# Moving the gate projections of the later tokens from the first eight attention steps to the last eight

## The chip, the cores and the metric

The kernel runs on all 8 cores of one Trainium2 chip. Each core takes one of the 8 sequences of the batch, and the cores exchange nothing. The metric is device time of the slowest core in microseconds (us).

## The reference

Each sequence has 1024 tokens of width 512. With `xn = layernorm(x)`, in float32:

```
q, k, v = xn @ wq, xn @ wk, xn @ wv        # 32 query heads, 8 key/value heads of width 16
q, k    = rope(q), rope(k)
s       = softmax(causal(q k^T / 4)) v @ wo
g       = silu(xn @ (ffn_weight * scale)^T + bias)
out     = x + s * g
```

The products `xn @ (ffn_weight * scale)^T` are the gate projections. They depend on nothing but the normalised tokens, and `g` is needed only where an output tile is finished.

## The kernel before

**Tiles.** Tokens are cut into 8 tiles of 128 (0 to 3 are the first half, 4 to 7 the later tokens). Attention runs in 16 steps: steps 0 to 7 take the 8 key/value heads for the queries of the first half, steps 8 to 15 for those of the later half. A step has one slot for each key tile it can see: 4 slots in steps 0 to 7, all of them on the causal diagonal (512, 384, 256, 128 columns), and 8 in steps 8 to 15 (four of 512 columns ahead of the diagonal ones). That makes 96 slots; slots 0 to 31 are the first eight steps, slots 32 to 95 the last eight, and step 14 begins at slot 80.

**A slot on TensorE (PE).** Four score products `ST` (into `st`, called by `scores`), the sums `PV` of the slot two before (into `o_ps`, by `weigh`), a share of the row maxima of coming steps (`A`, products into `pp`, by `small`), and filling work. ScalarE (ACT) takes the exponentials, four instructions for each slot (line 1153); GpSimd (POOL) masks diagonal ones; VectorE (DVE) reads each `A` product with a maximum (line 920). The `A` work is spread by `A_RATE` evenly over slots 0 to 81 by its columns, 28 pieces in eight slots, whatever filling work lies there.

**Filling work.** `FILL` holds it, `spread(ops, first, last)` lays a list of chunks evenly over slots. A chunk is a quarter of a projection job, one float32 product of 512 columns given in four strips of 32 output rows (`strips`, line 715; a `V` chunk is the same amount in smaller pieces). Jobs: `K`, `E`, `O` (keys, even and odd query rows), `V`, `F` (gate projection of a tile), `W`, `WP`, `WF` (output projection). Before the change, slots 2 to 8 hold K, E and O of the later half, slots 9 to 31 hold 28 chunks: (E,1,1), (O,1,1), (V,1), and F of tiles 4 to 7. Slots 37 to 52 hold 16 chunks of W for tiles 0 to 3, one in each slot. Slots 54 to 79 hold none. WP begins in slot 81.

**What follows a finished F job.** DVE adds the bias one slot after its last chunk (kind `Y`, line 1007, from `pp` to `y_f`), ACT takes the tanh two slots after (`TANH`, line 1120), DVE forms the gate three slots after (`G`, line 1012). `Y` waits that the gate two tiles before has been formed, since `y_f` has two buffers. WP and WF read the gates.

**Banks.** `pp` has four PSUM banks. `place_banks` gives each job, `A` piece and transpose a bank by planned times; a job keeps its bank from its first chunk until its reader has emptied it.

**Order.** Every engine runs its own instructions in program order. PE's order is `PROLOGUE`, the slots, `TAIL`. The side work of ACT, DVE, POOL and SyncE (SP, which issues the transfers) hangs on slot numbers: `EVAC` of E, O and V jobs on ACT, `ROPE` and `SPLIT` of the last query rows on POOL, `STORE` of them on SP.

Of the kernel before, what the change touches and what calls it, by code (L numbers as in the profile page):

```python
# [31 lines left out]
KV, R = 8, 4  # L32
NC = D // P
NT = S // P
HALF = S // 2
HT = NT // 2
# [7 lines left out]
STEPS = 2 * KV  # L44
# [11 lines left out]
FIRST = [min(z for z, q in enumerate(QUADS) if q[0] == s) for s in range(STEPS)] + [len(QUADS)]  # L56
# [50 lines left out]
def projection(jobs):  # L107
    return [("C", job, c) for job in jobs for c in range(NC)]
# [27 lines left out]
def spread(ops, first, last):  # L136
    for i, o in enumerate(ops):
        FILL[first + i * (last - first) // len(ops)].append(o)
# [3 lines left out]
Q_DONE = 9  # L142
W_FIRST = FIRST[KV] + 5
W_LAST = FIRST[KV] + 22
WHOLE = NT - 1
TAIL_FROM = 1
TAIL_MID = 1
# [2 lines left out]
for t in range(HT, NT):  # L150
    FILL[0].append(("T", t))
spread(projection([("K", 1), ("E", 1, 0), ("O", 1, 0)]), K1_FIRST, Q_DONE)
spread(projection([("E", 1, 1), ("O", 1, 1), ("V", 1)] + [("F", t) for t in range(HT, NT)]), Q_DONE, FIRST[KV])
spread(projection([("W", t) for t in range(HT)]), W_FIRST, W_LAST)


_early = [("C", ("WP", t), c) for t in (HT, HT + 1) for c in range(NC - 2)]
spread(_early, WP_EARLY, WP_FIRST)
spread([("C", ("WP", t), NC - 2) for t in (HT, HT + 1)]
       + [("C", ("WP", t), c) for t in range(HT + 2, WHOLE) for c in range(NC - 1)]  # L160
       + [("C", ("WF", WHOLE), c) for c in range(TAIL_FROM)], WP_FIRST, NZ)

# [42 lines left out]
POOL_FINAL = (HT, HT + 1)  # L205
_whole = [("C", ("WF", WHOLE), c) for c in range(NC - 1)][TAIL_FROM:]
TAIL = ([("PV", NZ - 2)] + _whole[:TAIL_MID] + [("PV", NZ - 1)] + _whole[TAIL_MID:]
# [99 lines left out]
for s in range(STEPS - 1):  # L307
    DVE_SIDE[O_SLOT[s] + 1] += [("DT", s), ("R", s)]
    POOL_SIDE[O_SLOT[s] + MUL_SLOT].append(("MUL", s))
    if s % 2:  # L310
        DVE_SIDE[O_SLOT[s] + BT_SLOT].append(("BT", s // 2))
for kind, tiles in (("W", range(HT)), ("WP", range(HT, WHOLE))):
    for t in tiles:
# [21 lines left out]
def build(nc, x, wqk, wv, wo, wf, wscale, wbias, rope_q, rope_k, edge_q, edge_k, out):  # L335
    with ExitStack() as ctx:
# [239 lines left out]
        def transfer(eng, name):  # L576
# [80 lines left out]
            elif kind == "OUT":  # L657
# [3 lines left out]
                elif n in POOL_FINAL:  # L661
                    eng.wait_ge(added, WHOLE + 1 + POOL_FINAL.index(n))
                else:
# [245 lines left out]
        def _(dve):  # L909
# [156 lines left out]
            for t in range(HT, NT):  # L1066
                if t not in POOL_FINAL:

                    if t < WHOLE:
                        dve.wait_ge(added, t + 1)  # L1070
# [247 lines left out]
```

## Time and profile before

| | |
|---|---|
| time, 3 runs | 328.48, 329.72, 330.74 us; median 329.72 |
| the profiled execution | 328.72 us |
| its slowest core | core 2, span 326.9 us |
| spans of the 8 cores | 322.7 to 326.9 us |
| granted TensorE clock | 0.995 (core 2) to 1.000 |
| busy on core 2 | PE 310.5, DVE 251.1, ACT 197.2, POOL 127.1 us |

The profiled time is 1.8 us more than the span of its slowest core. Busy shares are means over stages with different limits, and a PE shown busy is not PE at its peak, since pipelined products overlap. So the kernel is read slot by slot: a slot begins on the time line where its first exponential begins.

### The profile page before, as it was taken

Reading aid. Unit: us, or ns where it says so; the run is one execution under the profiler, and the core shown is the slowest. Engines: PE = TensorE matmul, PEld = TensorE weight load, DVE = VectorE, ACT = ScalarE, POOL = GpSimd, SP = SyncE. Lnnn points to the kernel's source line nnn. Section 1 sums busy time; section 2 is a strip of 40 time slices with the busy share of each in tenths; the row PEclk is TensorE's granted clock in tenths of the full one; section 3 lists DMA queues with packets and bytes.
Section 4 is the critical chain, followed back from the end, with each engine's and each line's share of the span. In section 5 each row is a group of like instructions: output and inputs, shape, how many; then the busy total and the mean of one; then the engine's idle time right before and its main releaser. Section 6 shows DMA issues by size and latency. Waiting matters only on the chain.

```text
span 326.9 us, 13576 instructions; the slowest of 8 cores (322.7 to 326.9 us)
## 1 busy us (share of the span) xinstructions
PE 310.5 (95%) x5943; PEld 181.3 (55%) x5943; DVE 251.1 (77%) x457; ACT 197.2 (60%) x436; POOL 127.1 (39%) x200
## 2 busy tenths in 40 slices
PE   6899998899999699999999999999999999999993
PEld 6866455576657566544545555555555555534440
DVE  4578978568898568999998868869999999921135
ACT  2113225454677447666685765766878788798950
POOL 5202976357476855532212223214121221224243
PEclk9999999999999979999999999999999999999999
DMA  7985685651031920610301002002010100000003
GB/s 196 304 265 144 155 180 119 145 133 57 4 92 24 206 37 3 188 62 5 82 4 53 35 2 85 35 4 85 2 55 3 56 3 4 4 4 2 2 2 128
DMA packets 15472, 24.26 MB, mean 74 GB/s; under 512 B 3358, under 2 KB 9366, under 8 KB 15190
## 3 DMA queue, kind: packets, MB, share of 16 engines
q1 hardware_dynamic: 14454, 22.22, 25.9%
q10 hardware_dynamic: 960, 1.18, 1.2%
q8 instruction: 47, 0.77, 1.0%
q14 instruction: 11, 0.09, 0.1%
HBM read 17.16 MB, written 6.03 MB: 71 GB/s over the span
## 4 chain that ended last, share of the span: by engine, by line
PE 81%; DVE 6%; ACT 4%; issue 3%; DMA 3%; SPq 1%; POOL 0%; DVEq 0%; ACTq 0%
PE pp L715 26%; PE st L715 19%; PE o_ps L888 16%; PE pp L820 7%; PE pp L720 6%; DVE mp L920 3%; ACT probs L1153 3%; PE pp L761 2%; DMA w_qk<-wqk 2%; PE pp L825 2%; PE pp L883 1%; DMA q_stack<-m_rows 1%; PE o_ps L883 1%; PE pp L843 1%; SPq L668 1%
## 5 line engine op out<-in xcount | busy, mean ns | idle before, releaser
L1153 ACT ACTIVATE probs<-st 128x512 f32<-128x512 f32 (+3 forms) x384 | 168.5, 495 | 78.1 <-PE st L715 76.3
L920 DVE TENSOR_REDUCE mp<-pp 128x1 f32<-128x512 f32 (+3 forms) x297 | 180.3, 651 | 32.2 <-PE pp L825 21.7
L715 PE MATMUL st<-q_stack,k_stack 99*32 99x512 bf16 (+3 forms) x1536 | 134.2, 327 | 1.7 <-ACT probs L1153 0.8
L1238 POOL TENSOR_SCALAR_AFFINE_SELECT probs<-probs 128x512 f32<-128x512 f32 x64 | 40.9, 638 | 112.6 <-ACT probs L1153 112.6
L715 PEld LDWEIGHTS st<-q_stack,k_stack 99*32 99x32 bf16 x1536 | 55.7, 97 | 42.3 <-ACT probs L1153 25.5
L888 PE MATMUL o_ps<-probs,v_ones 128*32 128x512 f32 (+3 forms) x704 | 75.9, 485 | 1.5 <-issue 1.5
L820 PE MATMUL pp<-k_stack,q_stack 96*32 96x352 bf16 (+10 forms) x916 | 66.7, 276 | 0.8 <-DVE mp L920 0.5
L825 PE MATMUL pp<-k_stack,q_stack 128*32 128x128 bf16 (+1 forms) x976 | 51.7, 200 | 2.6 <-issue 2.6
L715 PE MATMUL pp<-k_stack,q_stack 96*32 96x512 bf16 x512 | 52.4, 381 | 0.5
L820 PEld LDWEIGHTS pp<-k_stack,q_stack 96*32 96x32 bf16 x916 | 33.1, 96 | 25.3 <-issue 10.0
L825 PEld LDWEIGHTS pp<-k_stack,q_stack 128*32 128x32 bf16 x976 | 32.6, 97 | 19.6 <-issue 15.9
L715 PE MATMUL pp<-w_o,a_T 128*32 128x512 f32 x256 | 33.3, 593 | 0.2 <-DVE gate L1024 0.2
L715 PE MATMUL pp<-w_f,xn_T 128*32 128x512 f32 x224 | 29.8, 592 | 0.0
L888 PEld LDWEIGHTS o_ps<-probs,v_ones 128*32 128x32 f32 x704 | 24.8, 111 | 7.2 <-issue 2.4
L715 PEld LDWEIGHTS pp<-k_stack,q_stack 96*32 96x32 bf16 x512 | 16.5, 95 | 17.9 <-DVE mp L920 8.5
L715 PE MATMUL pp<-xn_T,w_qk 128*32 128x512 f32 x128 | 17.7, 592 | 0.0
L1111 ACT CAST parts<-ev 128x1024 bf16<-128x1024 f32 (+1 forms) x12 | 10.6, 899 | 10.1 <-DVE ev L557 9.0
L720 PE MATMUL pp<-xn_T,w_qk 128*128 128x128 f32 (+1 forms) x80 | 15.1, 342 | 1.1 <-DMA w_qk<-wqk 1.1
L1024 DVE SCALAR_TENSOR_TENSOR y_f<-pp,gate 128x512 f32<-128x512 f32 x3 | 2.1, 692 | 17.6 <-PE pp L715 17.6
L978 DVE STREAM_TRANSPOSE xn<-o_sb 128x512 f32<-128x512 f32 (+1 forms) x17 | 11.4, 670 | 4.8 <-ACT o_sb L1128 4.7
L479 POOL TENSOR_TENSOR a_pair<-xn,r_sum 128x256 f32<-128x256 f32 x15 | 9.3, 622 | 11.2 <-DVE r_sum L985 11.2
L720 PEld LDWEIGHTS pp<-xn_T,w_qk 128*128 128x128 f32 x80 | 10.4, 192 | 5.2 <-issue 4.1
(91 smaller groups left out, 275.5 us busy)
## 6 DMA issues: line engine op xcount, KB each, us to landing
q_stack<-q_parts SPq DMA_DIRECT2D x15, 192.0 KB, 3.4
q_parts<-parts SPq DMA_DIRECT2D x3, 768.0 KB, 6.0
x_t<-x SPq DMA_DIRECT2D x8, 256.0 KB, 6.2
out<-x_t SPq DMA_DIRECT2D x8, 256.0 KB, 2.1
q_stack<-q_parts SPq DMA_DIRECT2D x15, 128.0 KB, 3.5
w_qk<-wqk SPq DMA_DIRECT2D x5, 256.0 KB, 8.5
cos_sin<-rope_q SPq DMA_DIRECT2D x2, 512.0 KB, 6.6
w_f<-wf SPq DMA_DIRECT2D x1, 1024.0 KB, 11.9
```

What stands on the lines that cost most here:

```text
L479: queue.tensor_tensor(blocks(a_pair[:, pair % 2, :], cols)[:, :, side * HD:(side + 1) * HD], blocks(o_t[:, n % 2, :], cols)[:, :, 0:HD], r ...
L715: mm = nc.tensor.matmul(to[j:j + 32, :], stationary[:, j:j + 32], moving, start=start, stop=stop)
L720: return nc.tensor.matmul(to, stationary, moving, start=start, stop=stop)
L761: mm = nc.tensor.matmul(pp[half * KROWS + j:half * KROWS + j + STRIP, bank, e * KCOLS:(e + 1) * KCOLS], w_qk[:, 4, i, e * KROWS + j:e * KR ...
L820: nc.tensor.matmul(to[j:j + STRIP, 0:own], q_stack[0:DATA_ROWS, n % QBUF, one], k_stack[0:DATA_ROWS, first // HALF, g, 0:own], start=True, ...
L825: mm = nc.tensor.matmul(to[j:j + STRIP, own:width], q_stack[:, n % QBUF, one], k_stack[:, first // HALF, g, None, own:own + STRIP].to_broa ...
L888: mm = nc.tensor.matmul(o_ps[32 * h:32 * h + 32, first:first + n], v_ones[:, kt, s % KV, :], probs[:, z % PBUF, h, 0:n], start=(kt == 0), ...
L920: nc.vector.tensor_reduce(mp[:, n % 2, h:h + heads, column], got[:, 0:heads * width].rearrange("p (h k) -> p h k", h=heads), AX.X, ALU.max ...
L978: nc.vector.transpose(o_t[:, n % 2, cols], o_sb[:, n % 2, cols]).then_inc(o_turned, 1)
L1111: nc.scalar.copy(parts[:, n % 2, part, :, cols], ev[:, n % 2, :, cols]).then_inc(part_copied[n], 1)
L1153: nc.scalar.activation(probs[:, z % PBUF, h, 0:n], st[:, unit % ST_BANKS, 0:n], ACT.Exp).then_inc(exp_done, 1)
L1238: nc.gpsimd.affine_select(out=probs[:, z % PBUF, :, 0:P], in_=probs[:, z % PBUF, :, 0:P], pattern=[[0, R], [1, P]], compare_op=ALU.is_ge, ...
```

## The change

The 16 F chunks of tiles 4 to 7 leave slots 18 to 31 and are spread over slots 54 to 76, behind the W chunks of the first output tiles. The 12 chunks of (E,1,1), (O,1,1) and (V,1) are now spread over slots 9 to 20; slots 21 to 31 hold no filling work.

```diff
+F_LAST = FIRST[STEPS - 2] - 2
+LATER_GAP = 10
...
-spread(projection([("E", 1, 1), ("O", 1, 1), ("V", 1)] + [("F", t) for t in range(HT, NT)]), Q_DONE, FIRST[KV])
+spread(projection([("E", 1, 1), ("O", 1, 1), ("V", 1)]), Q_DONE, FIRST[KV] - LATER_GAP)
 spread(projection([("W", t) for t in range(HT)]), W_FIRST, W_LAST)
+spread(projection([("F", t) for t in range(HT, NT)]), W_LAST, F_LAST)
```

`Q_DONE` is 9, `FIRST[KV]` 32, `W_LAST` 54 and `F_LAST` 78. The last F chunks of tiles 4, 5, 6 and 7 now lie in slots 58, 64, 70 and 76 (before: 21, 24, 27, 31), the last chunks of E, O and V in 12, 16 and 20 (before: 11, 14, 18). Y, TANH, G, EVAC, ROPE, SPLIT and STORE move along by their slot numbers. The banks are planned anew.

## Rows read from the trace of the kernel before

**Rows 1.** The page, part 1 and the chain that ended last, by engine.
```profile
PE 310.5 (95%) x5943; PEld 181.3 (55%) x5943; DVE 251.1 (77%) x457; ACT 197.2 (60%) x436; POOL 127.1 (39%) x200
PE 81%; DVE 6%; ACT 4%; issue 3%; DMA 3%; SPq 1%; POOL 0%; DVEq 0%; ACTq 0%
```

**Rows 2.** Windows (start:end, length, busy us and count of each engine) between slot starts.
```profile
85.70:93.20 7.50, 6.99 (x179) 4.24 (x174) 7.50 (x16) 5.19 (x13) 3.32 (x7) 1.00 0.03 5
85.70:130.80 45.10, 41.79 (x1059) 28.26 (x1054) 35.42 (x67) 28.40 (x65) 29.29 (x43) 0.96 0.31 66
130.80:159.70 28.90, 28.60 (x582) 14.49 (x578) 27.31 (x49) 17.23 (x47) 11.61 (x18) 1.00 0.32 95
159.70:171.90 12.20, 11.78 (x248) 6.05 (x241) 12.08 (x24) 11.15 (x23) 1.41 (x5) 1.00 0.01 4
180.60:205.10 24.50, 24.50 (x458) 13.89 (x454) 19.73 (x35) 15.54 (x33) 6.51 (x11) 1.00 0.13 41
242.10:260.30 18.20, 18.10 (x401) 9.76 (x389) 17.92 (x34) 14.70 (x34) 4.00 (x9) 1.00 0.09 24
223.20:278.60 55.40, 54.83 (x1178) 29.27 (x1178) 53.91 (x99) 44.40 (x101) 13.27 (x28) 1.00 0.10 30
278.60:282.40 3.80, 3.80 (x104) 2.18 (x96) 3.54 (x7) 2.25 (x9) 1.35 (x3) 1.00 0.02 4
```

**Rows 3.** The same windows, the exponentials of line 1153 alone (ACT busy, count).
```profile
130.80:159.70 28.90, 15.03 (x41) 1.00 0.32 95
180.60:205.10 24.50, 15.05 (x32) 1.00 0.13 41
242.10:260.30 18.20, 14.38 (x33) 1.00 0.09 24
```

**Rows 4.** The chain of waits, 95 to 125 us, in order of time: start, length, what.
```profile
100.40 0.86 PE pp L715 x8
...
111.76 2.64 issue
```

**Rows 5.** Groups of DVE by shape, slots 22 to 31: count, busy us, mean ns, idle before.
```profile
L920 DVE TENSOR_REDUCE mp<-pp 128x1 f32<-128x512 f32 x26 | 17.0, 674 | 1.3 <-PE pp L715 1.2
L1012 DVE SCALAR_TENSOR_TENSOR gate<-gate,y_f 128x512 f32<-128x512 f32 x3 | 2.1, 695 | 0.0
L1007 DVE TENSOR_TENSOR y_f<-pp,bias_bc 128x512 f32<-128x512 f32 x3 | 2.0, 681 | 0.0
```

**Rows 6.** DVE in order of time, in slots 61 to 68: start, length, count.
```profile
243.68 6.73 DVE L920 TENSOR_REDUCE mp<-pp 128x1 f32<-128x512 f32 x12 [0.24 <-PE pp L715]
```

**Rows 7.** PE in order of time, in slot 17 of core 2.
```profile
111.54 0.22 PE L825 MATMUL pp<-k_stack,q_stack 128*32 128x128 bf16 x1
114.41 0.22 PE L825 MATMUL pp<-k_stack,q_stack 128*32 128x96 bf16 x3 [2.57 <-issue]
```

**Rows 8.** DMA queues, 108 to 115 us: packets, MB, share of the 16 engines.
```profile
q1 hardware_dynamic: 494, 1.21, 98.4%
q8 instruction: 1, 0.02, 1.1%
```

**Rows 9.** Spans and mean granted clock of cores.
```profile
core 2: 326.9 us, clock 0.995
core 6: 326.2 us, clock 0.999
```

**Rows 10.** Windows of ten us (columns as in rows 2, the granted clock third from the right).
```profile
60.00:70.00 10.00, 8.52 (x193) 6.51 (x190) 5.04 (x9) 3.37 (x10) 4.45 (x8) 1.00 0.38 91
110.00:120.00 10.00, 7.43 (x187) 5.89 (x181) 5.06 (x10) 3.59 (x10) 6.86 (x9) 0.83 0.53 101
```

**Rows 11.** SP's issues of the shifted maxima, all of the span: to landing, min/median/max.
```profile
L633 SPq DMA_DIRECT2D q_stack<-m_rows x48: 502/589/1332, 47.8 to 289.5; - x48
DMA to landing us min/median/max: 1.6/1.7/7.5
```

**Rows 12.** Group of ACT by shape: the tanh, slots 22 to 36.
```profile
L1120 ACT ACTIVATE gate<-y_f 128x512 f32<-128x512 f32 x4 | 2.5, 627 | 0.0
```

## The prediction

> **What bounds the kernel now.** I read the page first, for engine shares and the chain: PE is busy for 95% of the span and 81% of the chain is PE [rows 1]. That alone says that moving PE work from one place to another is worth nothing. It hides that DVE may have no room in one of the two places, so I cut the time line at slot starts and read windows [rows 2]; a slot is four exponentials, and the counts confirm the cut (41 for ten slots, 32 and 33 for eight) [rows 3]. To be seen in the windows, column by column:
> - Slots 22 to 31, 28.9 us: PE shows 28.6 us, but DVE 27.3 us too, 94%. Both are near their limit, with filling work in nearly every slot.
> - Slots 40 to 47, one W chunk each, take 24.5 us with DVE at 19.7; slots 62 to 69, the same eight phases of a step without filling work, take 18.2 us with DVE at 17.9, 98%. With chunks PE sets the pace, without them DVE does, with PE close behind.
>
> The maxima are why: 28 pieces in eight slots wherever filling lies, and DVE takes them end to end, twelve in 6.73 us, 0.56 us each [rows 6]. So the early slots, emptied of F, can't run faster than DVE, and the later slots, where DVE was just the limit, get PE work on top.
>
> **What leaves the early slots.** A chunk holds PE for 0.86 us in the chain [rows 4]. Sixteen make 13.8 us, the gain if PE alone counted.
>
> Slots 9 to 21: 16 chunks before, 12 after, so 4 x 0.86 = 3.4 us. In slots 9 and 10 DVE is busy for all of 7.5 us [rows 2], and slot 9 is one of those that lose a chunk; I count that one as nothing. DVE over all 13 slots is 35.4 of 45.1 us [rows 2], so the others come through: gain 2.6 us, between 0.9 and 3.4.
>
> Slots 22 to 31: 12 chunks leave, 10.3 us of PE, which would give 18.6 us. DVE loses three Y and three G (0.69 us each by their means, but back to back they take about 0.61, since neighbours overlap by some 0.08 us) [rows 5]: 27.3 - 6 x 0.61 = 23.6 us. Slots 62 to 69 show how close such a stretch comes to DVE's busy time: 18.2 for 17.9 [rows 2]. So 24.0 us. Gain 28.9 - 24.0 = 4.9 us, 3.9 if the coupling of the engines costs one us more, 10.3 if DVE did not bind. This term decides the sign of the sum: half of the PE time given free here is not collected.
>
> Slots 32 to 36 lose the last Y and G: 12.2 us with DVE at 12.1 and four full slots, in which PE is as full (11.8) [rows 2]. Gain 0.3 us, 0 to 1.2.
>
> The early sum is 7.8 us.
>
> **What comes to the later slots.** The twin windows price a chunk: (24.5 - 18.2) / 8 = 0.79 us, a little under 0.86, since 8 x (0.86 - 0.79) = 0.6 us of PE time was free behind DVE. F has 16 chunks over slots 54 to 76, two slots in three, each phase of a step getting two: 12.6 us. This is the lower end. Y and G cost more here than W's single DVE instruction did: a Y comes one slot after the last chunk, at 59, 65, 71 and 77, and just these slots have no chunk. DVE is already at 98% there, so up to 4 x 0.61 = 2.4 us, less what it can still work off in the chunk slots on both sides, where it has 0.6 us of room (24.5 against 19.7 in eight slots [rows 2]). G of tiles 4 to 6 falls in slots 61, 67 and 73, beside a chunk, at nothing: that room hides it, and without it they would be 1.8 us. I take 1.0 us for the Ys: 13.6 us, between 12.6 and 13.8 + 2.4 = 16.2. The G of tile 7 falls in slot 79, 3.5 of 3.8 us DVE in slots 78 and 79 [rows 2]: 0.5 us, 0 to 0.6. Later sum 14.1 us.
>
> **Edits with no price.** The tanh takes 0.63 us [rows 12] in slots 60, 66, 72 and 78 of ACT, which has 44.4 of 55.4 us there [rows 2], and PE's added time gives it more room; without it 2.5 us would be exposed. EVAC, ROPE, SPLIT and STORE of the last query rows move 1 to 3 slots on; nobody needs these rows before step 12, and POOL has 11.6 of 28.9 us in slots 22 to 31 [rows 2]. The masks queued behind ROPE and SPLIT on POOL would be what is late next. On SP the store moves from slot 22 to 24, with a w_o load behind it that slot 37 needs. The transfer of step 8's maxima, issued in slot 28 for slot 32, needs about 3 x 0.6 us of issuing and 1.7 us to land [rows 11], out of some 7 us that remain when four slots take 9.6.
>
> **A stall in slot 17.** PE stands for 2.6 us inside one `A` piece on no semaphore [rows 4, 7], while transfers fill 98% of the DMA engines and one instruction fetch passes in the same window [rows 8]. The shorter stream may put it elsewhere. I keep it as it is; between 2.6 us gained and 2 us more, it widens the range.
> The Trainium skill, Runtime: NRT & Kernel Launch, Instruction fetch mechanics, holds that the sequencer fetches the next block while it executes and that crossing a block is mostly hidden. By that rule the stall would be worth nothing to a move of code, and the sum would be the same. The trace speaks against it here: a gap of 2.57 us with no other releaser.
>
> **The sum.** 14.1 - 7.8 = +6.3 us. The profiled execution, 328.7 us (span 326.9 and 1.8 around it), would become 335.0; it lies 1.0 us under the median of the runs, 329.7, so the forecast is 336.0 us.
>
> **Rivals.**
> - **The early slots give everything back.** If DVE doesn't hold slots 22 to 31, they fall to 18.6 us and the early gain is 3.4 + 10.3 + 0.3 = 14.0 against 13.6 to 14.1: 329.7 us, not slower. For it: a busy figure of DVE is partly overlap, and 1.5 us of idle is spread through the stretch. Against: DVE's pieces are end to end at 0.56 us, and its own count leaves 23.6 us. It decides where the ten slots take under about 21 us.
> - **A bank and DVE together.** F keeps one of the four `pp` banks through nearly all of slots 54 to 77, so maxima have three, DVE loses its lead, and PE and DVE take turns. Priced at the full sum of both: 13.8 for chunks and 8 x 0.69 = 5.5 for Y and G, 19.3 - 7.8 = +11.5, 341.2 us. For it: DVE at 98% with four banks. Against: in slots 40 to 47 W also held a bank, and a chunk cost 0.79. It decides where slots 54 to 79 take over 75 us instead of 73.
> - **The slot 17 stall goes.** Core 2 saves 2.6 us and its lower clock; core 6, 0.7 us behind it [rows 9], sets the time, with a stall of its own: about 2.5 us less, 333.5 us.
> - **TensorE's clock.** In slots 22 to 31 PE would have 18.6 us of work in 24.0, 78%. At the lower level, 1.2 GHz in place of 2.4, that work takes 37.2 us: +13.2, 349 us. For it: after the stall at 111.8 the clock of the window falls to 0.83. Against: a window with PE at 8.5 of 10 us keeps 1.00 [rows 10], and the waits here are short ones between maxima.
> The Trainium skill, TensorE: Matmul & The Clock Gate, Part 1, says that the default state is throttled and activity releases it, which is a rule against this change. The trace agrees in slot 17, and in the fuller windows shows no fall.
>
> **How the numbers follow.** Chances: the forecast 0.62 (its own range 333 to 339), everything given back 0.10, bank and DVE 0.15, the stall gone 0.10, the clock 0.03. The range leaves out the clock, most of the first rival and the far end of the second: 331.5 to 340. A measurement of this kernel tells 1% from no change, 326.4 to 333.0. Below it: 0.03, from the first rival. Within: 0.06 of the first rival, 0.04 of the stall, 0.04 of the forecast, 0.14. Above: 0.83.
>
> **What the changed profile would show.** Slots 22 to 31 at 24.0 us with DVE at 98% or so and PE's waits on line 920 (wrong step if under 21 or over 26). Slots 9 to 21 at 42.5 on the profiled core. Slots 54 to 77 at 69.0 instead of 55.4, PE near 100%, DVE near 58 (wrong if under 66 or over 72). Slots 59, 65, 71 and 77 longer than their like before. Slots 80 on as before, 326.9 - 282.4 = 44.5 us to the end. The forecast fails if the early term is off by more than 3 us, or if the clock falls in the emptied slots.

## The result, and the profile after

The changed kernel takes 336.1 us (median) against 329.6 us, a ratio of 1.020 with a 95% interval of 1.016 to 1.025: 6.5 us slower. The forecast was 336.0 us. The total fits better than its terms do, so they are gone through one by one below. The median holds four executions, one of which was disturbed (354.2 us): without it the median is 335.5 us, 5.8 more than before, and the ratio, which leaves it out, stands for 5.1 to 8.2 us.

The profiled execution took 336.81 us, its slowest core again core 2, 335.0 us. The page of the changed kernel, part 1 and the chain by engine, answers to [rows 1]:

```profile
PE 312.6 (93%) x5943; PEld 187.8 (56%) x5943; DVE 251.5 (75%) x457; ACT 198.6 (59%) x436; POOL 127.2 (38%) x200
PE 68%; DVE 16%; DMA 5%; issue 5%; ACT 2%; SPq 1%; POOL 0%; DVEq 0%; ACTq 0%
```

The instruction counts are the same, as they must be when work is only moved. What changed is the chain: PE's share falls from 81% to 68%, DVE's rises from 6% to 16%, and idle issue from 3% to 5%. The page says that something waits on DVE, and not where.

Windows of the changed kernel between the same slot starts, core 2 (columns as in [rows 2]); in order: slots 9 to 21, 22 to 31, 32 to 36, 40 to 47, 54 to 77, 78 and 79, 80 to 87.

```profile
88.00:133.10 45.10, 39.37 (x1022) 28.21 (x1015) 34.83 (x66) 27.32 (x64) 27.40 (x42) 0.92 0.30 66
133.10:155.20 22.10, 20.93 (x476) 9.95 (x468) 22.07 (x43) 16.33 (x44) 12.94 (x19) 1.00 0.44 123
155.20:167.10 11.90, 11.88 (x255) 6.07 (x258) 11.76 (x23) 10.80 (x22) 1.53 (x6) 1.00 0.02 4
175.80:200.30 24.50, 24.50 (x457) 13.89 (x453) 19.72 (x35) 15.54 (x33) 6.51 (x11) 1.00 0.12 41
218.40:286.10 67.70, 67.04 (x1306) 41.98 (x1306) 59.93 (x106) 47.45 (x104) 13.58 (x28) 1.00 0.08 25
286.10:289.90 3.80, 3.80 (x104) 2.20 (x96) 3.53 (x7) 2.76 (x10) 1.35 (x3) 1.00 0.01 4
289.90:306.80 16.90, 16.45 (x258) 6.69 (x254) 5.95 (x13) 14.77 (x33) 4.11 (x9) 1.00 0.01 3
```

Against [rows 2]: slots 22 to 31 give back 6.8 us and 32 to 36 give 0.3, slots 54 to 77 cost 12.3, slots 80 to 87 cost 0.5 (before: 16.4). Slots 40 to 47, which the change doesn't touch, take 24.5 us in both. Slots 9 to 21 lost four chunks of work and take 45.1 us as before (median of the eight cores 44.1 us against 43.3); core 2 also reached slot 9 2.3 us later, which varies by core. 2.3 + 0 - 6.8 - 0.3 + 12.3 + 0.5 = 8.0 of the 8.1 us between the two profiled spans.

In slots 22 to 31 DVE is busy for 22.07 of 22.10 us. The chain of waits of the changed kernel there, 133 to 155 us, by line:

```profile
by line: DVE mp L924 75.3%; DVE xn L982 8.4%; issue 8.2%; DVE r_sum L989 3.1%; DVE a_T L1002 2.5%; PE pp L719 1.8%; PE st L719 0.9%; DVE m_rows L937 0.9%; DVE m_both L929 0.8%
```

Three quarters of the stretch is one maximum after another (line 920 has become 924). Before the change this chain was PE's with 10% of maxima in it.

Why slots 9 to 21 gave nothing is one line in PE's order of time, in slot 18 of the changed kernel; it answers to [rows 7]:

```profile
114.90 0.68 PE L719 MATMUL pp<-w_v,xn_T 128*32 128x128 f32 x15
119.02 0.87 PE L719 MATMUL pp<-w_v,xn_T 128*32 128x128 f32 x12 [3.44 <-issue]
```

The stall has grown from 2.6 to 3.4 us, and behind it the granted clock falls to 1.2 GHz (third column from the right, windows of 2 us):

```profile
114.00:116.00 2.00, 1.58 (x63) 1.31 (x53) 1.91 (x4) 1.87 (x5) 0.58 (x2) 1.00 0.96 184
116.00:118.00 2.00, 0.00 (x0) 0.00 (x0) 0.62 (x2) 0.00 (x1) 2.00 (x3) 0.93 1.00 172
118.00:120.00 2.00, 0.98 (x22) 0.93 (x26) 0.00 (x0) 0.00 (x0) 0.61 (x1) 0.50 0.16 41
120.00:122.00 2.00, 2.00 (x43) 1.54 (x39) 1.43 (x4) 0.77 (x2) 0.12 (x1) 0.50 0.03 8
```

PE does nothing from 116 to 118 us, with the DMA engines at a share of 1.00, then works at half clock. On the eight cores the stall is 1.5 to 4.0 us (before: 1.2 to 2.6).

### The profile page after: what moved, and what is told of

It is laid out like the page before. It is cut to its first block, busy times and chain, and to the rows that moved or that the text cites. A ratio compares the mean times of both kernels' runs of the same rounds, so it can differ in the third digit from the quotient of the medians.

```text
span 335.0 us, 13576 instructions; the slowest of 8 cores (328.3 to 335.0 us)
## 1 busy us (share of the span) xinstructions
PE 312.6 (93%) x5943; PEld 187.8 (56%) x5943; DVE 251.5 (75%) x457; ACT 198.6 (59%) x436; POOL 127.2 (38%) x200
## 4 chain that ended last, share of the span: by engine, by line
PE 68%; DVE 16%; DMA 5%; issue 5%; ACT 2%; SPq 1%; POOL 0%; DVEq 0%; ACTq 0%
PE pp L719 23%; PE st L719 17%; PE o_ps L892 15%; DVE mp L924 11%; PE pp L824 6%; PE pp L765 2%; DMA w_qk<-wqk 2%; PE pp L724 2%; DMA bias_bc<-bias 2%; DMA k_parts<-parts 2%; PE pp L829 1%; ACT probs L1157 1%; DVE xn L982 1%; PE pp L887 1%; PE o_ps L887 1%
## 5 line engine op out<-in xcount | busy, mean ns | idle before, releaser
L719 PE MATMUL st<-q_stack,k_stack 99*32 99x512 bf16 (+3 forms) x1536 | 137.7, 328 | 0.7 <-DMA q_stack<-m_rows 0.3
L719 PEld LDWEIGHTS st<-q_stack,k_stack 99*32 99x32 bf16 x1536 | 60.1, 97 | 36.8 <-ACT probs L1157 20.4
L892 PE MATMUL o_ps<-probs,v_ones 128*32 128x512 f32 (+3 forms) x704 | 77.8, 489 | 2.5 <-issue 2.5
L824 PE MATMUL pp<-k_stack,q_stack 96*32 96x352 bf16 (+11 forms) x916 | 69.0, 278 | 3.2 <-DVE mp L924 2.1
L719 PE MATMUL pp<-k_stack,q_stack 96*32 96x512 bf16 x512 | 54.1, 381 | 1.2 <-DVE mp L924 0.8
L829 PE MATMUL pp<-k_stack,q_stack 128*32 128x128 bf16 (+1 forms) x976 | 54.0, 201 | 0.4 <-issue 0.4
L824 PEld LDWEIGHTS pp<-k_stack,q_stack 96*32 96x32 bf16 x916 | 35.4, 97 | 27.8 <-DVE mp L924 11.9
L829 PEld LDWEIGHTS pp<-k_stack,q_stack 128*32 128x32 bf16 x976 | 34.9, 98 | 16.0 <-issue 12.5
L892 PEld LDWEIGHTS o_ps<-probs,v_ones 128*32 128x32 f32 x704 | 26.5, 111 | 8.1 <-issue 3.4
L719 PE MATMUL pp<-w_f,xn_T 128*32 128x512 f32 x224 | 29.8, 593 | 0.8 <-DVE y_f L1011 0.8
L719 PEld LDWEIGHTS pp<-k_stack,q_stack 96*32 96x32 bf16 x512 | 18.4, 95 | 18.5 <-DVE mp L924 10.0
L1115 ACT CAST parts<-ev 128x1024 bf16<-128x1024 f32 (+1 forms) x12 | 10.6, 903 | 10.3 <-DVE ev L561 9.0
L1181 POOL CAST m_parts<-m_both 128x16 bf16<-128x16 f32 x8 | 1.9, 238 | 32.0 <-DVE m_both L929 32.0
```

Source lines behind the costliest of these rows:

```text
L719: mm = nc.tensor.matmul(to[j:j + 32, :], stationary[:, j:j + 32], moving, start=start, stop=stop)
L824: nc.tensor.matmul(to[j:j + STRIP, 0:own], q_stack[0:DATA_ROWS, n % QBUF, one], k_stack[0:DATA_ROWS, first // HALF, g, 0:own], start=True, ...
L829: mm = nc.tensor.matmul(to[j:j + STRIP, own:width], q_stack[:, n % QBUF, one], k_stack[:, first // HALF, g, None, own:own + STRIP].to_broa ...
L892: mm = nc.tensor.matmul(o_ps[32 * h:32 * h + 32, first:first + n], v_ones[:, kt, s % KV, :], probs[:, z % PBUF, h, 0:n], start=(kt == 0), ...
L1115: nc.scalar.copy(parts[:, n % 2, part, :, cols], ev[:, n % 2, :, cols]).then_inc(part_copied[n], 1)
```

## The experiments

Two questions were left: whether DVE really bounds the emptied slots and the bare later ones, and what the stall is worth and comes from.

### Halving the maxima: who sets the pace in slots 22 to 31

Both kernels, with the maximum reading half the columns in the named slots (the runs of both stretches add `or 54 <= SLOT_OF.get(op, 0) < 78` to the condition):

```diff
+SLOT_OF = {o: z for z in range(NZ) for o in A_SLOTS[z]}
...
-                                            got[:, 0:heads * width].rearrange("p (h k) -> p h k", h=heads), AX.X,
+                                            got[:, 0:heads * width].rearrange("p (h k) -> p h k", h=heads)[
+                                                :, :, 0:width // (2 if 22 <= SLOT_OF.get(op, 0) < 32 else 1)], AX.X,
```

> The changed kernel, in which VectorE's maxima of the pieces planned in slots 22 to 31 read half of their columns (the maxima are then those of the first half of the keys). Theory (VectorE sets the pace of the emptied slots): slots 22 to 31 fall from 22.1 us to TensorE's own work there, 18 to 19.5 us, and the chain of waits in them is TensorE's instead of 75% maxima. Rival (TensorE, its weight loads or ScalarE set the pace there): they stay within 0.7 us of 22.1.

Measured: slots 22 to 31 take 19.6 us on core 0. On the other cores they take 19.7 to 20.0. The window of core 0, and the chain of waits from 133 to 153 us:

```profile
131.50:151.10 19.60, 18.98 (x485) 11.97 (x481) 15.69 (x45) 15.59 (x44) 12.45 (x19) 1.00 0.41 121
```

```profile
by line: ACT probs L1159 44.0%; PE o_ps L893 18.6%; PE st L720 14.0%; PE pp L720 10.9%; issue 4.9%; PE pp L825 4.2%; ACT o_sb L1134 3.4%; PE pp L830 1.1%; ACTq L1158 0.2%
```

So DVE was the bound: relieved of it, the stretch loses 2.4 us and no maximum is left in the chain. It misses the expected 18 to 19.5 by a little, and the chain is not TensorE's alone: ACT's exponentials hold 44% of it. PE's own 18.6 us is not reached; that the exponentials are what stands 1 us above it is read from the chain, and no run relieved them.

> The kernel before, with VectorE's maxima of the pieces planned in slots 22 to 31 and 54 to 77 reading half of their columns (maxima then of the first half of the keys). Theory (with filling work in nearly every slot TensorE sets the pace, without it VectorE): slots 22 to 31 hardly change, 28 to 28.9 us, where the same edit in the changed kernel took 2.4 of 22.1 us away; slots 54 to 77 fall from 55.3 to TensorE's own 53 to 54 us. Rival (VectorE is as much the limit before the change): slots 22 to 31 lose 2 us or more.

Windows of the kernel before with halved maxima, core 0: slots 22 to 31, 54 to 77 and 62 to 69.

```profile
130.50:158.60 28.10, 28.10 (x582) 14.71 (x578) 20.48 (x50) 17.20 (x47) 11.63 (x18) 1.00 0.33 98
222.10:276.80 54.70, 54.11 (x1178) 30.43 (x1178) 37.67 (x100) 44.25 (x101) 13.20 (x28) 1.00 0.10 31
240.50:258.60 18.10, 17.99 (x397) 9.87 (x387) 12.48 (x34) 14.65 (x34) 3.99 (x9) 1.00 0.08 24
```

The first half of the theory holds: with filling work, slots 22 to 31 lose 0.9 us. The second half falls: slots 62 to 69 go from DVE 98% busy to 69% and take 18.1 us instead of 18.2. DVE did not set the pace there, nor in slots 70 to 77 (18.1 instead of 18.2); slots 54 to 61 lose 0.5 of 18.9 us, and all 24 slots 0.7. The chain of waits of the kernel before would have said so, from 242.1 to 260.3 us:

```profile
by line: PE st L715 34.8%; PE o_ps L888 30.8%; PE pp L715 21.3%; PE pp L820 11.3%; PE pp L825 1.7%; issue 0.6%; PE pp L836 0.3%
```

There is no DVE in it. A busy share of 98% was read as a bound where the chain of that window holds none.

> The changed kernel with the same maxima halved in slots 22 to 31 and 54 to 77. Theory (a chunk costs 0.86 us of TensorE, and 12.4 instead of 13.8 us was paid only because VectorE's bound left room): slots 54 to 77 take 66.5 to 67.7 us, within 1.2 of the 67.7 with whole maxima, and the difference to the kernel before with halved maxima is 13 to 14 us. Rival (Y, G and the bank that F holds cost a good part of the 12.4): slots 54 to 77 fall under 65.5.

Measured: slots 54 to 77 of the changed kernel take 66.8 us with halved maxima, against 67.7 whole and 54.7 in the kernel before with halved ones. The first number lies in the theory's range. The halving saves 0.9 us here and 0.7 in the kernel before, which has no Y or G in these slots, so it doesn't price them: of the 12.3 us that the chunks and all that hangs on them cost, 12.1 stay when DVE is relieved. The difference is 12.1 us, not 13 to 14: a chunk with what hangs on it costs 12.1 / 16 = 0.76 us even where DVE is out of the way. That it costs less than its 0.86 has then, over all 24 slots, little to do with DVE.

Slots 70 to 77 of the changed kernel, core 2, and the same with halved maxima, core 7:

```profile
263.20:286.10 22.90, 22.25 (x434) 11.99 (x426) 19.78 (x35) 15.78 (x35) 3.69 (x8) 1.00 0.01 3
258.70:280.70 22.00, 21.92 (x432) 12.15 (x424) 13.72 (x36) 15.56 (x34) 3.68 (x8) 1.00 0.01 3
```

All that the changed kernel saves, it saves here; slots 54 to 61 (22.8 and 22.9 us) and 62 to 69 (21.9 in both, medians of the eight cores) don't move. So DVE costs some 0.8 us in the last eight slots, which hold the Ys of slots 71 and 77, and the slack behind DVE that a chunk can use lies in slots 54 to 61, 0.5 us. The two nearly cancel in the sum, and 12.3 against 12.1 hides both. In the bare slots PE's sequence has small waits on ScalarE that a chunk covers; that cause is only argued, from 12.7% of exponentials in the chain of slots 62 to 69 of the kernel before with halved maxima.

### Half of the chunks, scattered and dense

```diff
-spread(projection([("E", 1, 1), ("O", 1, 1), ("V", 1)] + [("F", t) for t in range(HT, NT)]), Q_DONE, FIRST[KV])
+spread(projection([("E", 1, 1), ("O", 1, 1), ("V", 1)] + [("F", t) for t in range(HT, HT + 2)]), Q_DONE, FIRST[KV])
 spread(projection([("W", t) for t in range(HT)]), W_FIRST, W_LAST)
+spread(projection([("F", t) for t in range(HT + 2, NT)]), W_LAST, FIRST[STEPS - 2] - 2)     # half_dense: W_LAST, W_LAST + 8
```

> Gate projections of tiles 6 and 7 alone are moved to slots 54 to 77 (8 chunks); those of tiles 4 and 5 stay in slots 9 to 31, where the 20 chunks left are spread evenly. Theory (the loss is VectorE's bound in emptied slots): with 20 chunks in 23 slots TensorE still sets the pace, so all 8 x 0.86 = 6.9 us come back there; the later slots pay 8 x 0.78 = 6.2 us or less. Time 329 us, from 328 to 331. Rival (the loss is proportional to what is moved): half of 6.5 us, 333 us.

Measured: 332.1 us, ratio 1.009 with an interval of 1.005 to 1.012. The expectation failed and the rival's 333 is nearer. Slots 22 to 31, 32 to 36 and 54 to 77 of core 5, and the chain of the first of them:

```profile
128.70:155.10 26.40, 26.00 (x542) 13.85 (x538) 24.82 (x46) 18.41 (x47) 13.67 (x21) 1.00 0.37 104
155.10:168.00 12.90, 12.14 (x256) 6.20 (x260) 12.36 (x24) 11.27 (x23) 1.85 (x6) 1.00 0.01 3
219.30:281.50 62.20, 61.42 (x1242) 31.43 (x1242) 56.76 (x102) 46.48 (x103) 13.21 (x28) 1.00 0.10 27
```

```profile
by line: PE pp L716 32.4%; DVE mp L921 18.8%; PE o_ps L889 15.6%; PE st L716 14.8%; PE pp L821 5.7%; issue 3.7%; DVE xn L979 2.3%; DVE gate L1013 2.3%; DVE y_f L1008 2.3%; DVE a_T L999 2.2%; DVE r_sum L986 0.9%; PE pp L826 0.8%; PE pp L837 
```

Slots 22 to 31 give 2.5 us for the four chunks that they lose, against 3.4 expected, with 19% maxima in their chain; slots 32 to 36 take 0.6 to 0.7 us more, for which no run gives the cause; and the eight chunks in the later slots cost 6.9 us, 0.86 each with their Ys and Gs. Slots 9 to 21, which lose four chunks too, give 2.7 us (median of the eight cores 40.6 against 43.3). So 4.6 us come back where 6.9 were expected. The chain of slots 22 to 31 holds both PE and DVE: the reading is that PE leads in a filled slot and DVE in the bare one behind it, so that the sum over slots is more than either total. No run tests it.

> The kernel with tiles 6 and 7 moved, their 8 chunks now one in each of slots 54 to 61 instead of one in three of slots 54 to 77. Theory (VectorE's room beside a chunk is lost when the slots around have none, so scattered chunks cost their full 0.86 and dense ones 0.79): slots 54 to 77 take 55.3 + 8 x 0.79 = 61.6 us in place of 62.2. Rival (the price is 0.86 anyway, the bank is what costs): 62.2 or more.

Measured, slots 54 to 61 and 62 to 69 of core 5; slots 70 to 77 take 18.2 us:

```profile
218.10:243.00 24.90, 24.79 (x470) 14.00 (x474) 20.61 (x37) 16.27 (x36) 5.87 (x11) 1.00 0.18 46
243.00:261.80 18.80, 18.78 (x398) 9.14 (x387) 18.77 (x35) 15.53 (x35) 3.35 (x8) 1.00 0.05 14
```

24.9 + 18.8 + 18.2 = 61.9 us, between the 61.6 of the theory and the 62.2 of the rival. In the eight filled slots a chunk costs (24.9 - 18.9) / 8 = 0.75 us, the 18.9 being the same slots before; 0.6 us follows in the bare slots behind, where DVE is at 18.77 of 18.80 with the last Y and G. The density matters, by a few tenths of a us.

### Only the spacing

E, O and V as in the changed kernel, all 16 F chunks in slots 22 to 31, with the key load early (next part):

```diff
-spread(projection([("E", 1, 1), ("O", 1, 1), ("V", 1)] + [("F", t) for t in range(HT, NT)]), Q_DONE, FIRST[KV])
+spread(projection([("E", 1, 1), ("O", 1, 1), ("V", 1)]), Q_DONE, FIRST[KV] - 10)
+spread(projection([("F", t) for t in range(HT, NT)]), FIRST[KV] - 10, FIRST[KV])
```

> The kernel before with the key load early, and of the change only the spacing: (E,1,1), (O,1,1), (V,1) in slots 9 to 20, all 16 F chunks in slots 22 to 31, none moved to the later slots. Theory (a chunk costs its TensorE time where TensorE sets the pace, wherever it stands): slots 9 to 18 take 29.9 and 19 to 21 take 9.5 us as in the changed kernel with the key load early, slots 22 to 31 take 28.9 + 4 x 0.86 = 32.4 us, so 327.9 us in all against 326.7 with the key load early alone, ratio 0.993 to 0.998. Rival (emptying and filling slots unevenly costs by itself, since VectorE's room is lost): slots 22 to 31 over 33.5 us, time 329 or more.

Measured: 328.1 us, ratio 0.995 with an interval of 0.992 to 0.999. Slots 9 to 18 take 29.8 to 30.3 us and 19 to 21 9.2 to 9.8. Slots 22 to 31 of core 5:

```profile
127.60:159.70 32.10, 31.94 (x622) 18.71 (x618) 28.06 (x50) 18.57 (x48) 13.18 (x20) 1.00 0.30 86
```

31.7 to 32.1 us on the eight cores against 32.4 expected: four more chunks cost 2.8 to 3.2 us, and slots 9 to 21 give about 2.3 back. Spacing alone costs little, some 0.6 us by the slots and 1.4 by the medians of the two runs (326.7 with the early load alone), and the theory stands: it is the slots that lose filling work, all of it or a third as in the run before this one, that don't give back what they should.

### The stall and the transfers

The later half's keys are loaded from the same place in SyncE's order as the query rows are stored and loaded, all within some 11 us. One edit, tried in both kernels, issues the key load ahead of that store:

```diff
-SP_SIDE[STORE_SLOT[3] + 3].append(("KLOAD", 1))
+SP_SIDE[STORE_SLOT[3] + 2].append(("KLOAD", 1))
```

> The changed kernel with one transfer earlier in SyncE's order: the load of the later half's keys is issued ahead of the store of query rows (slot 13 in place of 14), when the DMA engines are idle. Theory (TensorE's stall in slot 18 is an instruction fetch held up behind a burst of transfers, and the lower clock follows from it): the stall of 3.3 us and the clock's fall go, slots 9 to 18 take 31 us or less in place of 33.2 to 35.7, time 332 to 333.5 us. Rival (the stall belongs to the place in the code, not to the transfers): it stays at 3 us or more, 336 us.

> The kernel before with the same transfer moved. Theory (fetch behind a burst): the stall of 1.2 to 2.6 us in slot 17 goes, slots 9 to 18 take 31.5 to 32 us in place of 33.0 to 35.2, time 327 to 328.5 us, ratio 0.993 to 0.997. Rival (place in the code): no difference. Third: a burst arises where the load now lies and another fetch stalls there, no difference or slower by up to 1 us.

Measured: the changed kernel takes 330.1 us, ratio 1.003 (1.001 to 1.005), faster than expected; the kernel before takes 326.7 us, ratio 0.992 (0.990 to 0.994). No core of either has a stall over 0.4 us near slot 17 or 18 left. Slots 9 to 18 take 29.8 to 30.1 and 31.2 to 32.6 us. Windows of the changed kernel with the early load, core 7 (slots 9 to 18, 22 to 31), and of the kernel before with it, core 2 (9 to 18, 9 to 21):

```profile
86.10:116.20 30.10, 28.32 (x799) 19.29 (x794) 27.06 (x53) 20.56 (x49) 18.19 (x30) 1.00 0.38 97
125.70:147.90 22.20, 21.13 (x482) 10.37 (x478) 22.17 (x43) 16.39 (x45) 13.02 (x19) 1.00 0.49 122
```

```profile
86.60:118.90 32.30, 31.11 (x868) 21.84 (x864) 27.16 (x53) 20.68 (x49) 23.30 (x34) 1.00 0.36 91
86.60:128.80 42.20, 40.75 (x1058) 27.56 (x1054) 35.27 (x67) 28.36 (x65) 29.15 (x43) 1.00 0.28 70
```

The clock stays at 1.00 in all four. Without the stall in either, the change costs 330.1 - 326.7 = 3.4 us. With it, it costs 6.5. So some 3 us of the result, nearly half, are a stall made longer and the clock that falls behind it. The slots say the same: the median of slots 9 to 21 over the eight cores falls from 44.1 to 39.3 us in the changed kernel, by 4.8, and from 43.3 to 41.6 in the kernel before, by 1.7. The edit alone on the kernel before beats both kernels.

The traces also tell what the stall waits for. Queue q8 brings packets of 16 KB of instructions, closer together where TensorE takes more instructions (every 3.7 to 5.0 us around 104 us, every 5.9 to 6.9 around 240 us of the kernel before), so they are taken for TensorE's. Each stall has one such packet that comes late, 4.9 to 7.4 us after the one before it in the kernel before and 6.7 to 9.2 in the changed one, and on all sixteen cores TensorE goes on 1.3 to 1.8 us after it has landed. The later the packet, the longer the stall: 1.2 us behind 4.9 to 6.0, 2.6 behind 7.4, 4.0 behind 9.2. With the early load no packet after 104 us is more than 5.6 us behind the last.

```diff
-        z = max(z, A_START[s] - 6)
+        z = max(z, A_START[s] - (2 if s == KV else 6))
```

> The changed kernel with the load of step 8's query rows issued two slots later (17 in place of 15), the load of the keys left where it is. Theory (the fetch waits behind the whole burst, 1.9 MB in 11 us; any part of it taken away shortens the stall): the stall in slot 18 shrinks from 3.3 us to 0 to 2 us. Rival (the key load's many small packets alone do it): the stall stays at 3 us or more.

Measured: a stall of 3.2 to 3.9 us on all eight cores, 334.7 us. It tells nothing: SyncE has no other issue between the two slots, so the load of the query rows went out at 112.8 us, 26.6 us after slot 9 began, where the changed kernel's went at 113.9, 25.9 after it. Moving work by a slot number moves it only past what stands between.

> The kernel before with the key load early and 2.05 MB of needless transfers issued by SyncE from slot 60 on (weights and tables already used, loaded once more into tiles that nobody reads again). Theory (an instruction fetch queues behind whatever transfers stand in the DMA engines): TensorE, which had no gap there, stands for 1 to 4 us on no semaphore within 12 us of the burst's start, on most cores, and slots 54 to 69 take 1 to 4 us more than 37.1. Rival (the stall of slots 17 and 18 is not the fetch, or only small packets cause it): no gap over 0.9 us and 37.1 us unchanged.

Its edit, on the kernel before with the key load early:

```diff
+SP_SIDE[60].append(("BURST", 0))
...
+            elif kind == "BURST":
+                eng.wait_ge(st_full, 4 * 58)
+                eng.wait_ge(roped[5], roped_count(5))
+                for tile in range(5):
+                    eng.dma_start(w_qk[:, tile, :, :], wqk[tile]).then_inc(burst, 16)
+                eng.dma_start(cos_sin[:, :, :], rope_q[0]).then_inc(burst, 16)
+                eng.dma_start(w_v[:, :, :], wv.rearrange("(p c) n -> p c n", c=NC)).then_inc(burst, 16)
```

Measured, slots 54 to 69 and the ten us after the burst begins, core 0:

```profile
222.50:259.60 37.10, 36.67 (x792) 19.47 (x792) 36.32 (x67) 29.61 (x68) 9.22 (x19) 1.00 0.33 95
241.00:251.00 10.00, 9.80 (x248) 5.67 (x244) 9.72 (x18) 8.31 (x21) 2.64 (x7) 1.00 0.83 239
```

No stall, 37.1 us unchanged on all cores, with 239 GB/s passing. The expectation failed: a burst alone does not stall PE. The instruction packets do come late here, 7.8 to 9.3 us after the one before on the eight cores, where the kernel before has 5.9 to 6.9; what differs is how fast TensorE uses them up. In the later slots PE takes 492 instructions in ten us; around slot 15 a V chunk brings 32 products and 32 weight loads where any other has 8 and 8, and the two-us window from 104 us of the kernel before holds 206 instructions. The run tells one thing more: though its key load is early, core 0 has a stall of 1.7 us at 109.3 us and core 4 one of 0.9, each behind a late packet. So the early load doesn't take the stall away in every execution.

The rates gave the last pair, V's chunks first (the edit on the kernel before; on the changed kernel the same two lists swap):

```diff
-spread(projection([("E", 1, 1), ("O", 1, 1), ("V", 1)] + [("F", t) for t in range(HT, NT)]), Q_DONE, FIRST[KV])
+spread(projection([("V", 1), ("E", 1, 1), ("O", 1, 1)] + [("F", t) for t in range(HT, NT)]), Q_DONE, FIRST[KV])
```

> The changed kernel with V's four chunks first in the spaced stretch (slots 9 to 12, E and O behind them), the key load left in the burst. A V chunk has 32 products and 32 weight loads on TensorE where another has 8 and 8. Theory (the fetch is late because of the burst and hurts because V's chunks use up instructions fast just then; the 2.05 MB burst in the late slots did no harm): the stall near slot 18 falls from 3.3 us to under 1.5 on most cores, slots 9 to 18 take 30 to 32.5 us. Rival (the burst of small packets alone makes it): a stall of 2.5 us or more stays.

> The kernel before with V's chunks first in slots 9 to 12, the key load left in the burst. Theory (burst and fast use of instructions together): the stall of 1.2 to 2.6 us in slot 17 goes to under 0.9, slots 9 to 18 take 32 us or less. Rival (burst alone): it stays at 1.2 or more.

Measured on the kernel before: no stall over 0.7 us near slot 17 on any core, slots 9 to 18 at 31.4 to 32.4 us, 327.9 us in the one run (the kernel before beside it 329.4). On the changed kernel: two cores keep a stall of 1.4 us, slots 9 to 18 take 29.8 us on six cores and 31.5 on two, 332.6 us. Both fit the theory, with the burst left where it was: in the kernel before, the packets are 6.8 to 7.7 us apart behind it, and nothing stalls where chunks of 16 instructions stand in place of V's. Something else is late next, in the changed kernel, core 6, 100 to 145 us:

```profile
PE pp L824 <- DVE m_rows L937: 2.9, 1, 2.9
PE o_ps L892 <- POOL probs L1242: 1.6, 2, 1.3
```

The small transfers of step 5's maxima sit behind the same burst, and PE waits in slot 19 for the copy that waits for them. Six cores show this wait, 1.9 to 2.9 us. Slots 22 to 31 take 23.5 to 24.9 us instead of 22.1, with PE once waiting 1.3 us for a mask of GpSimd, which in its order now stands behind the rope and split steps of the last query rows. The kernel before with V first takes 31.0 us there instead of 28.9; PE waits for no mask on its core 6, but the three gates of DVE take 3.7 us instead of 2.1, one of them 1.98 us while GpSimd works on the last query rows. Why is not shown. So the order of V is no better place to mend it than the transfer.

## Why the prediction was right, and where its terms were off

**Direction and mechanism** were right: the early slots emptied of F are held by DVE's maxima, and the later slots pay for each chunk on PE. Two runs show the first: the chain of slots 22 to 31 is 75% maxima, and halving them takes 2.4 us off.

**Slots 22 to 31, forecast 24.0 us, measured 22.1.** The gain was 6.8 us, not 4.9. The floor was mis-sized: 27.3 us of DVE's busy time less 6 x 0.61, and 0.4 of idle time on top that wasn't there. In 28.9 us DVE was not packed, and then its busy time overstates what it needs: a maximum of 512 columns shows 0.68 us, but packed the next instruction begins 0.60 after it. Nor is a maximum 0.56 us, as the prediction read from twelve in 6.73: four of the twelve are shorter ones of 384 columns, 0.46 apart. The groups of these twelve in the kernel before:

```profile
L920 DVE TENSOR_REDUCE mp<-pp 128x1 f32<-128x512 f32 x7 | 4.6, 682 | 0.2 <-PE pp L715 0.2
L920 DVE TENSOR_REDUCE mp<-pp 128x1 f32<-128x384 f32 x4 | 2.2, 547 | 0.0
L920 DVE TENSOR_REDUCE mp<-pp 128x2 f32<-128x512 f32 x1 | 0.7, 682 | 0.0
```

Counted by kind, at the spacings that the kernel before shows between neighbours, the 42 instructions that begin in the emptied slots need 29 x 0.60 + 4 x 0.46 + 4 transposes x 0.62 + 3 x 0.15 + 0.3 for two small ones = 22.5 us, near the 22.1 measured. The upper bound of 10.3 us was too far as well: with DVE relieved the stretch stops at 19.6 to 20.3, with the exponentials first in its chain.

**Slots 54 to 77, forecast 69.0, measured 67.7.** A chunk at 0.79 by the twin windows came out at 12.3 / 16 = 0.77: the measured pair was a good price. The reason given for it was wrong. DVE did not set the pace of the bare slots, save for 0.5 us in slots 54 to 61, and with it halved the price stays 0.76. The 1.0 us set aside for the four Ys is not to be found in the sum, since the lower end of 12.6 us already lies above the 12.3 measured with them; DVE costs some 0.8 us in slots 70 to 77 alone.

**The G of tile 7** was put at 0.5 us in slot 79; its cost came in slots 80 to 87, 16.4 to 16.9 us.

**Slots 32 to 36** gave 0.3 us, as forecast.

**Slots 9 to 21, forecast 42.5 on core 2, measured 45.1.** The four chunks do give about 2.2 us where no stall hides it: slots 9 to 18 went from 31.7 to 29.9 and slots 19 to 21 from 9.9 to 9.5 between the two kernels with the early key load. The prediction kept the stall as it was; it grew from 2.6 to 3.4 us, the clock fell for longer, and this took the gain back. It is the largest miss of a term: 2.6 us on core 2, and by the medians of the eight cores 3.1 us of added stall and clock, where up to 2 us more had been allowed. The rival in which the stall goes away went the other way.

**The sum** came out close because the misses cancel: without the stall the change is worth +3.4 us and not +6.3, and the stall adds some 3. On core 2 the terms measured come to 0 - 6.8 - 0.3 + 12.3 + 0.5 = +5.7 us, and the span grew by 8.1, since slot 9 began 2.3 us later, for which the prediction has no term. That the median and the forecast lie 0.1 us apart is luck, and says nothing for the terms.

**The other rivals.** The early slots didn't give everything back: 6.8 of 10.3 us. A bank and DVE together didn't take the full sum of both, 12.3 of 19.3. The clock did not fall in the emptied slots, where PE's busy time was 20.93 of 22.10 us and the granted clock 1.00; it fell behind the stall, after a stretch in which PE did nothing at all. The Trainium skill, TensorE: Matmul & The Clock Gate, Part 1, lets activity release the throttle; the trace agrees with this at 118 us, where the clock is 0.50 after PE has stood since 115.6, and gives no fall in the emptied slots. The Trainium skill, Runtime: NRT & Kernel Launch, Instruction fetch mechanics, calls a block's crossing mostly hidden. In most places of this kernel it is, a 2 MB burst included, behind which the instruction packets lay 7.8 to 9.3 us apart; where a burst meets V's chunks it costs 1.2 to 4.0 us. The runs show that this needs both the transfers and the dense instructions, and the traces that TensorE goes on 1.3 to 1.8 us after the late packet has landed; what holds the packet back among the transfers is argued and not shown.

## What to carry to other kernels

Before moving work between two stretches, read the chain of waits of each stretch by itself, and price the emptied one by the count of the next engine's instructions times their packed spacing, kind by kind, not by its busy time less what leaves. Price the filled one by a twin window that already carries such work. A stall on no semaphore beside full DMA engines is no constant: look at what transfers it stands behind before letting anything shift near it.

## What the runs showed of the hardware that was not expected

- TensorE stood for up to 4.0 us on no semaphore where a burst of transfers met chunks of 64 instructions each. Issuing one transfer earlier, or moving those chunks, removed it in the profiled executions of the kernel before, and the first of these was worth 0.8% (ratio 0.992); in a further run with the early transfer two of eight cores kept 0.9 and 1.7 us. Each stall ended 1.3 to 1.8 us after a late 16 KB packet of instructions had landed. A burst of 2.05 MB at 239 GB/s over ordinary code stalled nothing.
- Behind a stall of 3.4 us the granted clock was 0.50 in two windows of 2 us; behind 1.5 us (core 0 of the changed kernel) it stayed at 1.00, as it did behind 3.1 us on core 7; slots 9 to 18 took 31.6 us on core 0, 33.2 on core 7 and 35.6 on core 2. Yet it fell to 0.50 behind a stall of 1.9 us (core 5 of the kernel before with halved maxima), so the length of the stall alone doesn't decide it.
- An engine 98% busy, relieved of 30% of its time (17.9 to 12.5 us), left the stretch at 18.1 us instead of 18.2.
